# First two units' q and k projections interleaved in four PSUM banks, with fewer warm-up transposes and a changed split order

**Trace summary.** How to read it: one execution, slowest core, us unless ns; L and a number is a source line. 1 busy time by engine, 2 the same in 40 slices (tenths; PEclk the granted TensorE clock), 3 DMA queues, 4 the chain that set the end, 5 groups by cost and what they waited for, 6 DMA issues and landing times.

```text
span 253.7 us, 5552 instructions; the slowest of 8 cores (252.3 to 253.7 us)
## 1 busy us (share of the span) xinstructions
PE 236.8 (93%) x2002; PEld 192.0 (76%) x2002; DVE 150.1 (59%) x351; ACT 142.0 (56%) x484; POOL 128.4 (51%) x143
## 2 busy tenths in 40 slices
PE   4979899999999989987999999999999998899994
PEld 2747677888888778856888888878779996677773
DVE  2718597555658965525555544552383267899863
ACT  2465755447666632557666666352444447786760
POOL 2186834868658883108322663433435987772000
PEclk9979999999999999999999999999999999999999
DMA  4879995453220002100100000000000000000000
GB/s 106 209 188 269 231 288 180 99 141 93 50 83 0 3 0 59 60 1 0 43 0 3 0 3 0 1 3 0 16 4 0 3 0 0 3 3 16 4 16 26
DMA packets 11005, 13.95 MB, mean 55 GB/s; under 512 B 993, under 2 KB 7778, under 8 KB 10978
## 3 DMA queue, kind: packets, MB, share of 16 engines
q1 hardware_dynamic: 10832, 13.53, 20.1%
q10 hardware_dynamic: 146, 0.07, 0.1%
HBM read 13.27 MB, written 0.33 MB: 54 GB/s over the span
## 4 chain that ended last, share of the span: by engine, by line
PE 79%; DVE 9%; ACT 6%; issue 2%; POOL 2%; DMA 1%; POOLq 0%; DVEq 0%; ACTq 0%
PE pA L664 19%; PE pB L664 15%; PE pY L664 12%; PE pS L664 12%; PE pO L664 8%; PE pT_ L742 6%; ACT prob L530 3%; PE pS L816 2%; DVE nmx L1094 2%; PE pY L974 2%; PE pT_ L974 1%; DVE oT L1114 1%; DMA ident<-in_ident 1%; DVE q_rest L1027 1%; DVE kT L1088 1%
## 5 line engine op out<-in xcount | busy, mean ns | idle before, releaser
L530 ACT ACTIVATE prob<-pS,nmx 128x128 f32<-128x128 f32 x160 | 56.2, 377 | 26.8 <-DVE nmx L1094 26.8
L391 POOL TENSOR_TENSOR prob<-prob,rden 128x512 f32<-128x512 f32 x40 | 40.8, 1039 | 54.6 <-DVE rden L1103 54.4
L1094 DVE TENSOR_REDUCE nmx<-pS 128x4 f32<-128x512 f32 x40 | 25.8, 686 | 31.3 <-PE pS L664 31.3
L530 ACT ACTIVATION_READ_ACCUMULATOR prob<-pS,nmx 128x1 f32 x160 | 34.7, 217 | 0.0
L521 ACT ACTIVATE pT<-pT_ 128x512 f32<-128x512 f32 x29 | 17.6, 607 | 30.4 <-PE pT_ L742 30.3
L742 PE MATMUL pT_<-ident,prob 128*128 128x128 f32 x160 | 24.5, 276 | 1.8 <-ACT pT L521 1.4
L1088 DVE COPY kT<-pB 128x512 f32<-128x512 f32 x20 | 13.8, 689 | 20.4 <-PE pB L664 20.4
L664 PE MATMUL pS<-kT,qT 64*128 64x128 f32 x320 | 23.5, 286 | 1.6 <-ACT prob L530 1.3
L664 PEld LDWEIGHTS pS<-kT,qT 64*128 64x128 f32 x320 | 19.7, 189 | 6.1 <-issue 6.1
L742 PEld LDWEIGHTS pT_<-ident,prob 128*128 128x128 f32 x160 | 19.1, 141 | 6.2 <-issue 3.3
L664 PE MATMUL pO<-pT,V 128*64 128x128 f32 x320 | 21.9, 279 | 0.7 <-ACT pT L521 0.7
(11 more groups left out here) (247 smaller groups left out, 553.0 us busy)
## 6 DMA issues: line engine op xcount, KB each, us to landing
staging<-in_k SPq DMA_DIRECT2D x5, 320.0 KB, 6.3
staging<-in_v SPq DMA_DIRECT2D x4, 320.0 KB, 5.0
staging<-in_q SPq DMA_DIRECT2D x3, 320.0 KB, 2.9
strA<-in_wo SPq DMA_DIRECT2D x1, 800.0 KB, 7.6
strB<-in_wo SPq DMA_DIRECT2D x1, 800.0 KB, 7.5
staging<-in_q_rest SPq DMA_DIRECT2D x3, 240.0 KB, 5.3
row<-in_rows SPq DMA_DIRECT2D x1, 640.0 KB, 10.4
staging<-in_w SPq DMA_DIRECT2D x2, 320.0 KB, 2.9
```

The costliest lines, as they stand in the source:

```text
L391: pool.tensor_tensor(v, v, rden[:, u % 2, hh, :].unsqueeze(2).broadcast_to([P, B, N]), ALU.mult).then_inc(norm_done, 1)
L530: last = nc.scalar.activation(prob[:, u % 2, hh, b * N:(b + 1) * N], pS[hh][:, b * N:(b + 1) * N], ACT.Exp, bias=nmx[:, u % 2, hh, b:b + 1 ...
L1094: nc.vector.tensor_reduce(nmx[:, u % 2, hh, :], pS[hh][:, :].rearrange("p (b n) -> p b n", b=B), AX.X, ALU.max, negate=True).then_inc(m_do ...
```

**Starting point.**

| | before |
|---|---|
| median of 3 runs | 257.65 us (257.47 to 257.84) |
| profiled execution, its own time | 255.47 us |
| span of its slowest core | 253.7 us (cores 252.3 to 253.7) |
| PE busy | 236.8 us, 93% |
| DVE, ACT, POOL busy | 150.1, 142.0, 128.4 us |
| chain that ended last | PE 79%, DVE 9%, ACT 6%, issue 2%, POOL 2%, DMA 1% |

**Task.**

```python
# x: (32, 128, 160), context: (32, 128, 256), float32
def _L0_xattn_ref(x, context, ...):
    n = _layer_norm(x, ln1_g, ln1_b)
    x = x + _attention(n, n, a1_wq, a1_wk, a1_wv, a1_wo, a1_bo)        # 20 heads of 64
    n = _layer_norm(x, ln2_g, ln2_b)
    x = x + _attention(n, context, a2_wq, a2_wk, a2_wv, a2_wo, a2_bo)
    x = _geglu_ff(_layer_norm(x, ln3_g, ln3_b), ff_w1, ff_b1, ff_w2, ff_b2) + x
    return x
x = _L0_xattn_ref(...)
x = _L1_xattn_ref(x, context, ...)   # 20 heads of 8; 77 text and 51 further keys, two softmaxes
```

**Patch.** The 24 warm-up transposes become 12, and the small product that spreads the layer norm's rows, which stood behind the third of them, goes ahead of them all; the two ScalarE-issued loads swap their order to match. q and k of units 0 and 1 are made together: k of unit 0 in pB, q of unit 0 in pA, k of unit 1 in pY1 and q of unit 1 in pY0, pass by pass, where before k 0, q 0, q 1, k 1 came one after the other. Units 0 and 1 thus leave the step loop for q and k (`FIRST`). ScalarE makes the high parts of chunks 0 to 3 before the norm (before: 0 and 1), 4 to 7 after it, then the two q copies, then chunks 8 and 9; chunks 10 and 11 come after the exponentials of unit 0. GpSimd makes the low parts of chunks 2 to 9 before its first division (before: 2 to 11), so that all later chunks move by two places in its list.

```diff
-WARM_UP, ROW_AT = 24, 2
+WARM_UP = 12
...
 DVE_LOWS = range(14, 16)
-POOL_FIRST = 12
+POOL_FIRST = 10
 CHUNKS_A_STEP = 2
...
+FIRST = ((0, 0), (0, 1))
 def bank_tiles(projection, own):
     tiles = [(projection, 0, 0)]
     for a in range(2):
         for s in range(STEPS):
-            if s < PAIRS and (a, s) != (0, 0) and (projection == "q" or a == 0 or s >= K_AHEAD):
+            if s < PAIRS and (a, s) not in FIRST and (projection == "q" or a == 0 or s >= K_AHEAD):
                 tiles.append((projection, a, s))
...
+        q1_full, q1_done, k1_full, k1_done = (sem(n) for n in ("q1_full", "q1_done", "k1_full", "k1_done"))
         ident_in, ln1_in, ln1_full, rows_in, const_in, ctx_in, wA_in, wB_in, kv1_in, stored = (
...
+            def second_q_copy():
+                act.wait_ge(q1_full, 1)
+                nc.scalar.activation(qT[:, 1, :], pY0[:, :], ACT.Copy, scale=SCALE).then_inc(q1_done, 1)
             def q_copy(a, p):
...
+            nc.scalar.dma_start(ln1[:, :], rows[0:2].rearrange("r c -> (r c)").unsqueeze(0)).then_inc(ln1_in, 16)
             nc.scalar.dma_start(ident[:, :], ident_d).then_inc(ident_in, 16)
-            nc.scalar.dma_start(ln1[:, :], rows[0:2].rearrange("r c -> (r c)").unsqueeze(0)).then_inc(ln1_in, 16)
-            for i in range(2):
+            for i in range(4):
                 high(i)
             act.wait_ge(pool_const, 4)
             norm_halves(0)
-            for i in range(2, 6):
+            for i in range(4, 8):
                 high(i)
             q_copy(0, 0)
-            for i in range(6, 10):
+            second_q_copy()
+            for i in range(8, 10):
                 high(i)
...
                 for s in range(STEPS):
-                    if s < PAIRS and (a, s) != (0, 0):
+                    if s < PAIRS and (a, s) not in FIRST:
                         q_copy(a, s)
-                    if (a, s) == (0, 1):
-                        for i in range(10, EARLY):
-                            high(i)
                     if a == 0 and s == CTX_AT:
...
                         exps(a, s - 1)
+                    if (a, s) == (0, 1):
+                        for i in range(10, EARLY):
+                            high(i)
...
                 u = a * PAIRS + p
-                pe.wait_ge(a_done, A_AT["q", a, p] + 1)
-                pe.wait_ge(b_done, B_AT["k", a, p] + 1)
+                if (a, p) == (0, 1):
+                    pe.wait_ge(q1_done, 1)
+                    pe.wait_ge(k1_done, 1)
+                else:
+                    pe.wait_ge(a_done, A_AT["q", a, p] + 1)
+                    pe.wait_ge(b_done, B_AT["k", a, p] + 1)
                 if u >= 1:
...
+            def first_products():
+                tiles = [(0, "k1", pB, 0), (2, "q1", pA, 0), (0, "k1", pY1, 1), (2, "q1", pY0, 1)]
+                full = [b_full, a_full, k1_full, q1_full]
+                for i in range(4):
+                    for (chunk, name, bank, p), to in zip(tiles, full):
+                        if i == 0:
+                            pe.wait_ge(hi_done[chunk], 1)
+                            pe.wait_ge(nhi_done, 1)
+                        elif i == 1:
+                            pe.wait_ge(lo_done[chunk], 1)
+                        elif i == 2:
+                            pe.wait_ge(nlo_done, 1)
+                        else:
+                            pe.wait_ge(lo_done[chunk + 1], 1)
+                            pe.wait_ge(n_ready, 1)
+                        l, r = terms(name, slice(p * P, (p + 1) * P), slice(0, T), False)[i]
+                        last = mm(bank[:, :], l, r, i == 0, i == 3)
+                        if i == 3:
+                            last.then_inc(to, 1)
+                waited.update(range(4))
+            pe.wait_ge(pool_const, 4)
+            pe.wait_ge(ln1_in, 16)
+            mm(pS1[:, 0:2 * C], ones[:, :], ln1[:, :], True, True).then_inc(ln1_full, 1)
             pe.wait_ge(ident_in, 16)
-            for i in range(WARM_UP):
+            for _ in range(WARM_UP):
                 nc.tensor.transpose(pS0[:, 0:P], ident[:, :], ident[:, :])
-                if i == ROW_AT:
-                    pe.wait_ge(pool_const, 4)
-                    pe.wait_ge(ln1_in, 16)
-                    mm(pS1[:, 0:2 * C], ones[:, :], ln1[:, :], True, True).then_inc(ln1_full, 1)
             norm_transposes(0)
-            keys(0, 0, norm=0)
-            into_a(A_AT["q", 0, 0], "q1", slice(0, P))
+            first_products()
             for a in range(2):
...
                             last.then_inc(cT_full, 1)
-                    if s < PAIRS and (a, s) != (0, 0):
+                    if s < PAIRS and (a, s) not in FIRST:
                         into_a(A_AT["q", a, s], f"q{a + 1}", slice(s * P, (s + 1) * P), norm=1 if (a, s) == (1, 0) else None)
                     if LAG_T <= s < PAIRS + LAG_T:
                         p_transposes(a, s - LAG_T, 0)
-                    if s < PAIRS and (a, s) != (0, 0) and (a == 0 or s >= K_AHEAD):
+                    if s < PAIRS and (a, s) not in FIRST and (a == 0 or s >= K_AHEAD):
                         keys(a, s)
...
+            def second_k_copy():
+                dve.wait_ge(k1_full, 1)
+                nc.vector.tensor_copy(kT[:, 1, :], pY1[:, :]).then_inc(k1_done, 1)
             def maxima(a, p):
...
             k_copy(0, 0)
+            second_k_copy()
             def split_chunks(s):
...
                         t_copy(a, s - LAG_T, 0)
-                    if s < PAIRS and (a, s) != (0, 0) and (a == 0 or s >= K_AHEAD):
+                    if s < PAIRS and (a, s) not in FIRST and (a == 0 or s >= K_AHEAD):
                         k_copy(a, s)
```

**Predicted.** A serial start sets the pace until about 20 us, then TensorE, busy nearly throughout. 257.65 less 4.7 for unit 2's earlier q, a few tenths given back: 253.2 us, range 251.9 to 254.9.

**Effect.** New time over old: 0.9872, so faster.

The changed kernel takes 254.21 us (median), where the kernel before took 257.84 us beside it: the ratio is 0.9872, 95% interval 0.9831 to 0.9913, so 3.3 us less, at least 2.2 and at most 4.4. Executions in which a whole die ran at a much lower clock are left out everywhere; of the changed kernel with 24 warm-ups that leaves a trace and no time, and of the changed kernel's repetition one time.

What follows compares the result with a forecast made beforehand.

Steps and rivals of the forecast that it cites:

- the start: Serial stretch before about 20 us; its saving should move the rest forward, unit 2's q starting 4.7 us sooner.
- the clock's term: TensorE before unit 2's q: a stretch at 0.66 may follow its wait, costing up to 1.7 us.
- the new wait: TensorE waits a little before unit 2's q, for GpSimd's low part of chunk 9, ready near 17.7 us.
- The norm's transposes near 8.3 us, 1.5 us sooner: At the start: twelve warm-ups of 0.20 us, row product first, let the layer norm's transposes begin sooner.
- The sixteen matmuls done near 12 us, first scores near 13: Units 0 and 1: matmuls fill each other's waits for low parts; first scores begin about 6 us sooner.
- GpSimd's string of 7.1 us, unit 2's q at 17.7 us, 4.7 us sooner: Low parts of chunks 4 to 9 start near 10.6 us, end near 17.7; unit 2's q starts there, before 22.42.
- Little given back afterwards: After unit 2's q: a few tenths of a us given back; GpSimd seems to have slack for chunks 10 onwards.
- the way to a slower end that the prediction named: Transfers hold back weights, VectorE's later splits lose the gain, one more 2 us division delays TensorE: 259.5 us; slower 0.04.

Runs made afterwards that it cites:

- the changed kernel's repetition: The changed kernel itself, run again unaltered on the chip on which the single parts were run: 253.87 us, one time.

**Why the prediction was right, and what it mis-sized.**

Forecast were 253.2 us, within 251.9 to 254.9; measured were 254.21. The direction and the range held, the range in part by luck. The gain of 3.3 to 3.6 us is some 1 us less than forecast, and its main part came from a cause that the sum had not booked as a gain: the sum took the start 2 us too large and left out a gain of some 2 us from the clock, and these two errors partly cancel.

**The main cause is TensorE's clock at the start: the fall that the slowest core had there is gone.** In the kernel before, TensorE waited 0.7 us for the low part of q and 0.7 us for the copy of q, and was busy 2.4 of the 4 us from 12 to 16. Right after, the granted clock was 0.57 from 16 to 20 us on two of the eight cores in the profile, that is at the lower of the two levels, 1.2 GHz, for most of it. A core pays for that, and the slowest core sets the time: in 18 of 20 further runs of the kernel before, it was one with a mean clock of 0.987, at 255.2 to 256.1 us, where cores at 0.998 or more took 252.9 on average and cores at 0.993, like the two in the profile, 253.5. Eight transposes of the identity in those two waits, with every split left late, took the kernel to 255.5 us from 257.7, with no core below 0.999. So about 2.1 us of the time before are the clock. In the changed kernel none of 40 core spans has a clock below 0.993.

Two parts of the change, each put alone into the kernel before, also end the fall to 0.987. Moving only ScalarE's high parts of q ahead of the layer norm's copies, two numbers in the code, took it to 253.94 from 257.64, level with the whole change: the wait for the low part of q goes, that for the copy stays, and no core is below 0.999. The four-bank products alone gained 1.4 us with none of 64 core spans below 0.993, although the first product of unit 2's q started no sooner than before (21.8 us on average, before 21.6). The 1.6 us by which the early high parts beat the added transposes go with a q of unit 0 that no longer waits for its low part; they were not taken apart further. The cores at 0.987 were seen in run times. No trace of the kernel before has one, so that their fall lies in this stretch is inferred from its going with these three edits, and from the one trace that has such a core: with the changed kernel's products made one after the other, its clock was 0.50 from 12 to 16 us, 0.68 from 16 to 20 and 1.00 after that.

The Trainium skill, in "TensorE: Matmul & The Clock Gate", section "Part 1: The HAM clock gate", says that the array's clock passes a gate which is throttled by default and which activity releases. The trace agrees: with the two waits filled by work that computes nothing, the clock of 0.57 did not come and 1.00 stayed.

**The step that failed: the size and the sign of the clock's term.** The prediction said that a stretch at 0.66 "may follow" the new wait, that it cost up to 1.7 us, "though it also stood in the time before", and left a few tenths for it. The profile showed it on the slowest core, in 15 to 20 us, where the change takes the wait away; it belonged in the sum as something removed, worth about 2.1 us when both waits were filled with work, and larger than the profile showed, since the profiled execution (255.47 us) had none of the cores at 0.987 which the usual execution has.

**The norm's transposes near 8.3 us, 1.5 us sooner.** 8.25 us on the slowest core, but not for the reason given. The warm-ups ended at 6.9 us there; VectorE waited 1.70 us for the second half of x. On the fastest core they began at 6.63.

**The sixteen matmuls done near 12 us, first scores near 13.** On cores 4 and 6, 13.5 and 13.3 us. On the others 15.1 to 16.9, mean of all eight 15.2: most ran the first half of these matmuls 0.43 us apart, not 0.23. With 24 warm-ups in the changed kernel they stood 0.24 us apart on every core; nothing else was changed, so the slow pace comes with the short warm-up. The wait for the layer norm behind the warm-ups does not decide it: core 5 had no such wait and the slow pace, cores 4 and 6 waited there, at most 0.4 us at a time, and had the quick one. On core 1, the last at 16.86, the early high parts had a price that the prediction did not book: ScalarE waited 1.15 us for the load of q's left-over rows, which now stand ahead of the norm's copies, and TensorE 1.03 us for such a copy.

**GpSimd's string of 7.1 us, unit 2's q at 17.7 us, 4.7 us sooner.** Right as a mechanism: on the fastest core the string ran from 10.44 to 17.60 us, and q waited 1.20 us for it and began at 17.70. On the slowest core it began 1.85 us later, behind x and the slow pace, and q began at 19.56. The mean over the cores went from 21.6 to 18.9 us, 2.7 sooner, so this term was 2 us too large.

**Little given back afterwards.** On the slowest core there is one new wait. The chain of waits of the changed kernel on core 3 has, as start, length and what:

```profile
1.23 4.24 DMA xc<-in_x
...
15.03 8.47 DMA staging<-in_k_rest
...
23.93 0.69 DVE kT L1121
24.66 1.21 PE pB L673 x4
```

The left-over rows of the next k weights were asked for at 15.03 us and landed 8.5 us later. VectorE stood before them, its copy of k came late, and TensorE waited 0.8 us for that copy. In the kernel before, the same core asked for these rows at 16.78 us and had them 7.2 us later, so asking 1.75 us sooner brought them only 0.5 sooner. This is the way to a slower end that the prediction named, transfers that keep the weights from coming sooner, on one core and at a price under 1 us.

So the four-bank products, the shorter start and the later chunks together lower the mean core by 0.9 us (251.7 us with the early high parts alone, 250.8 with the whole change) and the slowest by nothing (252.2 and 252.3), because x's arrival and the slow pace spread the cores from 249.5 to 252.4: in both traces of the changed kernel the cores whose first scores begin after 16 us are the slowest, 251.4 to 252.4 us, and the others take 249.5 to 250.8. The products alone, in the kernel before, gained 1.4 us; the short start alone 1.2. The products' gain does not add to that of the early high parts, at least in part because both end the same fall of the clock. Undone one at a time in the changed kernel, the order of the products cost 1.7 us and the early high parts 1.3; the interval of the second overlaps with that of the whole change, and the clock also fell at later places in that set, so these two shares are not settled.

**What to carry to other kernels.**

When the time is that of the slowest of eight cores, look at the mean clock of every core in many runs before reading one profile: two short waits of TensorE can be followed by a stretch at the lower clock, on some cores and not on others, and the maximum collects it. A few idle transposes in the waits tell in one run how much of a gap's price is the clock and how much is the gap. And a part that lowers the mean core buys nothing while another cause, here a late load or a slow start, spreads the cores.

**What was not expected of the hardware.**

The clock's row can miss a slow stretch. On core 2 of the changed kernel the first products stood 0.43 us apart from 11.26 to 13.39 us, and its windows give a clock of 0.65 (10 to 12 us) and 0.50 (12 to 14) there. On core 3 they have the same spacing at the same place, and the row says 1.00 (timeline of core 2, then the window of core 3):

```profile
11.26 0.63 PE L673 MATMUL pA<-n_hi,q_hi 128*128 128x512 f32 x1
11.69 0.63 PE L673 MATMUL pY<-n_hi,k_hi 128*128 128x512 f32 x1
```

```profile
10.00:14.00 4.00, 4.00 (x13) 2.82 (x12) 2.82 (x5) 3.06 (x6) 2.62 (x4) 1.00 0.62 143
```

The spacing of equal matmuls is the better witness: 512 columns in 0.43 us is the pace of 1.2 GHz. In the kernel before the two agree from 16 to 18 us: 0.43 us apart on cores 2 and 4, where the row shows the fall, and 0.23 on the other six. On this the Trainium skill, in "TensorE: Matmul & The Clock Gate", section "Seeing it yourself", warns that recorded clock events can be unreliable; this case bears it out.

The second of the two loads of x, issued half a microsecond behind the first, let VectorE wait between nothing and 1.8 us on different cores of one execution.
